# Dense layers of seven tiles after the last cross step, the cross bias inside the folded weights, and the cross weights on another DMA queue

**Trace summary.** How to read it: one execution, slowest core, us unless ns; L and a number is a source line. 1 busy time by engine, 2 the same in 40 slices (tenths; PEclk the granted TensorE clock), 3 DMA queues, 4 the chain that set the end, 5 groups by cost and what they waited for, 6 DMA issues and landing times.

```text
span 1976.6 us, 34846 instructions
## 1 busy us (share of the span) xinstructions
PE 1733.9 (88%) x10330; PEld 1455.2 (74%) x10330; DVE 1635.1 (83%) x6277; ACT 925.0 (47%) x2490; POOL 1261.4 (64%) x1112
## 2 busy tenths in 40 slices
PE   0487898999999999999999999999999999998511
PEld 0264565666666799999999999999999998665311
DVE  5578698787887349994699779959998999998897
ACT  3446557655665355555555555555555652000000
POOL 6755576665672288998799889988988992000000
PEclk9788899999999999999999999999999999999855
DMA  6676776665564258992489759958977888999996
GB/s 184 170 225 197 223 218 198 192 201 154 174 179 127 74 188 268 300 313 82 128 295 307 240 164 307 308 192 272 307 261 242 276 274 301 401 384 370 407 395 254
DMA packets 156089, 481.89 MB, mean 244 GB/s; under 512 B 22276, under 2 KB 34529, under 8 KB 155772
## 3 DMA queue, kind: packets, MB, share of 16 engines
q1 hardware_dynamic: 124394, 412.07, 60.8%
q0 software_dynamic: 19200, 61.47, 11.0%
q10 hardware_dynamic: 12306, 6.12, 1.1%
HBM read 478.04 MB, written 1.54 MB: 243 GB/s over the span
## 4 chain that ended last, share of the span: by engine, by line
PE 68%; DVE 13%; issue 8%; DMA 4%; ACT 4%; POOL 2%; SPq 0%; ACTq 0%; DVEq 0%
PE ps L1306 22%; PE ps L1317 17%; PE ps L1310 11%; PE ps L1282 8%; DVE le L810 5%; DVE full L789 3%; DMA w<-in_w 3%; PE ps L1148 3%; DVE junkv L683 3%; PE ps L1176 2%; PE ps L1244 2%; POOL x L643 1%; PE ps L1264 1%; ACT pm L926 1%; DVE w7L L798 1%
## 5 line engine op out<-in xcount | busy, mean ns | idle before, releaser
L653 POOL TENSOR_TENSOR crossL<-full,crossH 128x512 fp32r<-128x512 f32 (+1 forms) x528 | 640.7, 1229 | 172.0 <-ACT crossH L1050 166.4
L789 DVE SCALAR_TENSOR_TENSOR full<-ps,gate,wins 128x512 f32<-128x512 f32 (+3 forms) x924 | 495.5, 557 | 209.3 <-PE ps L1282 207.4
L810 DVE SCALAR_TENSOR_TENSOR le<-le,ps 128x300 f32<-128x300 f32 x1600 | 651.7, 457 | 3.7 <-DMA le<-in_le 3.6
L1317 PE MATMUL ps<-w,full 128*128 128x300 f32 x1896 | 560.2, 430 | 19.7 <-DMA w<-in_w 19.5
L1306 PE MATMUL ps<-w7H,crossH 128*128 128x300 f32 x1892 | 538.1, 302 | 0.5 <-DVE w7L L798 0.5
L1306 PE MATMUL ps<-w7L,crossH 128*128 128x300 f32 x1892 | 533.8, 300 | 0.0
L1050 ACT ACTIVATE crossH<-full 128x512 fp32r<-128x512 f32 (+1 forms) x528 | 310.4, 588 | 417.4 <-DVE full L789 335.4
L643 POOL DMA_INDIRECT x<-in_table,idx x400 | 392.8, 982 | 121.3 <-issue 115.8
L1317 PEld LDWEIGHTS ps<-w,full 128*128 128x128 f32 x1896 | 347.7, 194 | 127.1 <-DMA w<-in_w 30.4
L1306 PEld LDWEIGHTS ps<-w7L,crossH 128*128 128x128 f32 x1892 | 356.6, 189 | 12.9
L1306 PEld LDWEIGHTS ps<-w7H,crossH 128*128 128x128 f32 x1892 | 356.1, 188 | 6.8 <-DVE w7L L798 2.7
(11 more groups left out here) (100 smaller groups left out, 984.5 us busy)
## 6 DMA issues: line engine op xcount, KB each, us to landing
le<-in_le SPq DMA_DIRECT2D x320, 750.0 KB, 4.8
w<-in_w SPq DMA_DIRECT2D x521, 300.0 KB
x<-in_table,idx POOLq DMA_INDIRECT x400, 3.4
wins<-rows_out ACTq DMA_DIRECT2D x7, 640.0 KB, 4.5
stage<-in_pick SPq DMA_DIRECT2D x1, 1502.0 KB, 6.1
w<-in_w SPq DMA_DIRECT2D x2, 703.1 KB
rows_out<-qT ACTq DMA_DIRECT2D x7, 150.0 KB
h<-in_vi SPq DMA_DIRECT2D x1, 710.0 KB, 4.8
```

Source lines behind the costliest of these rows:

```text
L653: nc.gpsimd.tensor_tensor(crossL[:, p % NH, 0:n], full[:, ring(p, 0, len(active(p)))], crossH[:, p % NH, 0:n].bitcast(f32), ALU.subtract). ...
L789: last = nc.vector.scalar_tensor_tensor(full[:, ring(p, n, w)].rearrange("p (t b) -> p t b", b=P), ps[:, ABANK + BUNCH_OF[p] % 2, shared(p ...
L810: last = nc.vector.scalar_tensor_tensor(le[:, c % ZR, k % ZK, :], le[:, c % ZR, k % ZK, :], 1.0, ps[:, OUT_BANK[t], 0:EMB], ALU.mult, ALU. ...
L1317: last = nc.tensor.matmul(ps[:, ACC + SLOT[t], 0:EMB], full[:, ring(s, n, 1)], w7[:, m % WS, k, :], start=False, stop=(s == END[t] - 1))
```

**Starting point.**

| | before |
|---|---|
| median of 3 runs | 1980.37 us |
| profiled execution, its own time | 1978.49 us |
| span of its trace | 1976.6 us |
| TensorE matmul busy | 1733.9 us (88%) |
| VectorE busy | 1635.1 us (83%) |
| ScalarE busy | 925.0 us (47%) |
| GpSimd busy | 1261.4 us (64%) |
| TensorE's waits for the DMA of `w7` | 19.5 us in all, 20 times |
| moved by DMA | 481.89 MB, mean 244 GB/s |
| chain that ended last | TensorE 68%, VectorE 13%, issue 8%, DMA 4%, ScalarE 4% |

**Task.**

```python
mask = jnp.sign(jnp.sum(jnp.abs(x), axis=2))[..., None]
q1 = _attn_pool(x, mask, w1, b1, w2)
q2 = _attn_pool(x, mask, w3, b3, w4)
h = jnp.concatenate([q1, q2], axis=1) @ w5 + b5
f6 = h @ w6 + b6
iu, ju = jnp.triu_indices(E, k=1)                 # E = 300: 44850 pairs
g = (v @ v.T)[iu, ju]
cross = h[:, iu] * h[:, ju] * g
f7 = cross @ w7 + b7                              # w7 is 44850 x 300
out8 = jnp.concatenate([f6, f7], axis=1) @ w8 + b8
z = jnp.einsum('bu,bku->bk', out8, label_embedding)
...
h = jnp.concatenate([z, dense_ctx], axis=1)       # 200 + 16 numbers
h = jnp.maximum(h @ W_top1 + b_top1, 0.0)
h = jnp.maximum(h @ W_top2 + b_top2, 0.0)
y = h @ W_top3
```

**Patch.** The top units of a tile are placed no earlier than step `NSTEP + 4`, which is past the last cross step. The cross bias `b7` times the lower half of `w8` is added to the bias row of the folded weights by three more small products, and the product of `ones` and `bias`, which opened each accumulator, is gone; the first product of a tile's steps now opens it. The loads of `w7` move from SyncE's program to ScalarE's: the first five after the folded weights are copied out, the others at the head of each step, with the same waits as before.

```diff
@@ plan
             if done == KEYS:
                 zend[t] = s
-                b = s + 1
+                b = max(s, NSTEP + 3) + 1
                 for u in range(TOP):
                     b = place(("top", t, u), b) + 1
@@ SyncE
-                             (ident[:, :], t_ident), (bias[:, :], t_bias)):
+                             (ident[:, :], t_ident)):
                 sp.dma_start(dst, src).then_inc(att_in, 16)
...
-            ahead = 2 * WS - 2
             first_le = max(FROM, UNIT_AT["tail", BT - 1, TAIL - 1]) + 20
-            n, c = 0, 0
-            for s in range(-LA - ahead, LOOPS):
-                while n < len(PAIR_BEGIN) and PAIR_BEGIN[n] <= s + ahead:
-                    load_w7(n)
-                    n += 1
+            c = 0
+            for s in range(-LA, LOOPS):
@@ ScalarE
+            def load_w7(n):
+                if n >= WS:
+                    if n - WS in SPLIT_PAIRS:
+                        r = SPLIT_PAIRS.index(n - WS)
+                        if on_pool(r):
+                            act.wait_ge(low_w7_pool, low_counts(r)[0])
+                        else:
+                            act.wait_ge(low_w7_dve, low_counts(r)[1])
+                    else:
+                        act.wait_ge(summed, PAIR_END[n - WS] + 1)
+                kp = PAIR_BEGIN[n] % KT // 2
+                act.dma_start(w7[:, n % WS, :, :].rearrange("p k u -> p (k u)"), t_w7[kp, :, :]
+                             ).then_inc(w7_in[n % WS], 16)
...
+            loaded = 0
+            while loaded < WS:
+                load_w7(loaded)
+                loaded += 1
             absolutes(1, range(ROWS_FIRST, XT))
...
+            ahead = 2 * WS - 2
             for s in range(-LA, LOOPS):
+                while loaded < len(PAIR_BEGIN) and PAIR_BEGIN[loaded] <= s + ahead:
+                    load_w7(loaded)
+                    loaded += 1
                 for p in LEFT_AT.get(s, ()):
@@ TensorE, fold_weights
-                                                w8[0:k, c, :], start=(c == 0), stop=(c == 2))
+                                                w8[0:k, c, :], start=(c == 0), stop=(a > 0 and c == 2))
+                    if a == 0:
+                        for c in range(3):
+                            nc.tensor.matmul(ps[0:CH + 1, FOLD, 0:EMB], w6T[0:CH, c, EMB + 1:EMB + CH + 2],
+                                             w8[0:CH, 3 + c, :], start=False, stop=(c == 2))
@@ TensorE, add
-                    if JOIN[t] == s:
-                        if BEFORE[t] is not None:
-                            pe.wait_ge(f7_out, BEFORE[t] + 1)
-                        nc.tensor.matmul(ps[:, ACC + SLOT[t], 0:EMB], ones[:, :], bias[:, :],
-                                         start=True, stop=False)
+                    if JOIN[t] == s and BEFORE[t] is not None:
+                        pe.wait_ge(f7_out, BEFORE[t] + 1)
...
-                                                w7[:, m % WS, k, :], start=False, stop=(s == END[t] - 1))
+                                                w7[:, m % WS, k, :], start=(s == JOIN[t]), stop=(s == END[t] - 1))
```

More of the change, by code:

```diff
@@ L382, in block_of, with build @@
     return max(t - 1, 0) // PARTS
-def build(nc, t_table, t_ids, t_offs, t_le, t_w7, t_vi, t_vj, t_att, t_w5, t_w6, t_w8, t_bias,
+def build(nc, t_table, t_ids, t_offs, t_le, t_w7, t_vi, t_vj, t_att, t_w5, t_w6, t_w8,
           t_wt1, t_bt1, t_wt2, t_bt2, t_wt3, t_dense, t_ident, t_sel, t_mask, t_pick, out):
@@ L415, in build @@
         ident = sb("ident", [P, P])
-        ones = sb("ones", [1, P])
         pick = sb("pick", [P, WIN + (LEFT * 2 + 1) * P], f32r)
         unity = pick[:, WIN + LEFT * 2 * P:]
-        bias = sb("bias", [1, EMB])
         h2 = sb("h2", [P, BT, H2W])
@@ L486, in build @@
         w1row = sb("w1row", [ATT, 2, XW], at=ends["w2rep"])
-        w6T = sb("w6T", [CH + 1, 3, EMB + 1], at=ends["w7"])
+        w6T = sb("w6T", [CH + 1, 3, EMB + 1 + CH + 1], at=ends["w7"])
         assert ends["w6T"] <= ends["full"] and ends["w1row"] <= ends["bsel"] and ends["stage"] <= ends["wins"]
@@ L571, in _ @@
                 sp.dma_start(dst, src).then_inc(const_in, 16)
[L573 to L585, removed]
             def load_le(c):
@@ L623, in _ @@
         def _(pool):
-            nc.gpsimd.memset(ones[:, :], 1.0).then_inc(init_done, 1)
             nc.gpsimd.memset(padrow[:, :], PAD).then_inc(init_done, 1)
@@ L629, in _ @@
             nc.gpsimd.memset(neg_at[:, :, :], LEAST).then_inc(init_done, 1)
-            pool.wait_ge(att_in, 8 * 16)
+            pool.wait_ge(att_in, 7 * 16)
             for n in range(2 * BT):
@@ L817, in _ @@
             dve.wait_ge(wv_ready, 1)
-            dve.wait_ge(init_done, 7)
+            dve.wait_ge(init_done, 6)
             scores(0, range(ROWS_FIRST))
@@ L942, in tail_unit @@
                     if j == 0:
-                        act.wait_ge(init_done, 7)
+                        act.wait_ge(init_done, 6)
                         if t > 1:
@@ L1129, in _ @@
         def _(pe):
-            pe.wait_ge(att_in, 8 * 16)
+            pe.wait_ge(att_in, 7 * 16)
             for head in range(2):
@@ L1306, in add @@
                             nc.tensor.matmul(ps[:, ACC + SLOT[t], 0:EMB], crossH[:, s % NH, cols(n, 1)], w,
-                                             start=False, stop=False)
+                                             start=(s == JOIN[t] and w is wh), stop=False)
                     pe.wait_ge(low, split_steps(s))
@@ L1317, in add @@
                         last = nc.tensor.matmul(ps[:, ACC + SLOT[t], 0:EMB], full[:, ring(s, n, 1)],
-                                                w7[:, m % WS, k, :], start=False, stop=(s == END[t] - 1))
+                                                w7[:, m % WS, k, :], start=(s == JOIN[t]), stop=(s == END[t] - 1))
                 last.then_inc(summed, 1)
             pe.wait_ge(wv_ready, 1)
-            pe.wait_ge(init_done, 7)
+            pe.wait_ge(init_done, 6)
             pool_rows(0, range(ROUNDS))
@@ L1389, in chunks @@
         return np.concatenate([m, more], axis=0)
-    folding = np.zeros((CH + 1, 3, EMB + 1), np.float32)
+    folding = np.zeros((CH + 1, 3, EMB + 1 + CH + 1), np.float32)
     m = np.concatenate([a["L0_rec_w6"][0:CH], a["L0_rec_b6"][None], a["L0_rec_w6"][CH:]], axis=0)
-    folding[0:CH] = m.T.reshape(3, CH, EMB + 1).transpose(1, 0, 2)
+    folding[0:CH, :, 0:EMB + 1] = m.T.reshape(3, CH, EMB + 1).transpose(1, 0, 2)
+    folding[0:CH, :, EMB + 1 + CH] = a["L0_rec_b7"].reshape(3, CH).T
     folding[CH, 0, CH] = 1
@@ L1404 @@
         "w8": chunks("w8", "b8"),
-        "bias": a["L0_rec_b7"][None],
         "wt1": a["W_top1"].reshape(2, 108, HID1).transpose(1, 0, 2),
```

**Predicted.** TensorE was taken to bind the cross stage, with VectorE full from 1500 us. Savings of 18 + 2 + 3.5 + 2 - 1 = 24.5 us gave 1956 us, range 1944 to 1968.

**Outcome.** The edit saved 1.5% of the run time.

| | before | after |
|---|---|---|
| median of four runs | 1980.25 us | 1949.91 us |
| span of the trace | 1976.6 us | 1946.0 us |
| TensorE matmul busy | 1733.9 us (88%) | 1741.1 us (89%) |
| VectorE busy | 1635.1 us | 1637.9 us |
| moved by DMA | 481.89 MB | 482.02 MB |

The ratio is 0.985, with a 95% interval of 0.9837 to 0.9862: 30.3 us less. The engines' busy times are within 0.5% of those of before; the work has only moved.

The account below looks back on a forecast made before the run.

Parts of the forecast that it names:

- The dense layers of tiles 0 to 3: Run before 1500 us, where TensorE binds; moving them to the tail saves 4.5 us a tile, 18 us.
- Tile 4: Its dense layers run after 1600 us; moving them saves perhaps half of 4.5 us, counted as 2 us.
- Tile 5: Its dense layers run after 1750 us; moving them saves nothing, as transfers bind there.
- The bias products: Two instructions of some 0.3 us each where a tile joins; dropping them gives 3.5 us.
- The other queue: Takes the weights from behind the key rows; TensorE waits 19.5 us for them in all; saves 2 us.
- The tail: After the last cross step: seven chains needing 60 to 70 of 100 us fit; SyncE's output waits cost 1 us.
- The way to a slower kernel: ScalarE's waits delay high parts, blocked SyncE starves key scores: 35 us together, ending at 1991 us; chance of slower 0.04.

**Why the prediction was right, and where its sizes were off.**

The kernel took 30.3 us less, 1949.91 against 1980.25 us, and the main cause is that the dense layers of six tiles no longer stand among the cross steps in TensorE's in-order program, where they held up the work that sets the pace. The seventh tile's stood where TensorE was idle before. With them moved alone the kernel took 25.5 us less (1953.97 against 1979.44 us); moved back in the changed kernel they cost 24.4 us (1974.27 against 1949.91 us).

- **The dense layers of tiles 0 to 3, forecast at 4.5 us each, 18 us.** Moved alone they gave 4.8, 4.7, 4.1 and 5.2 us, 18.8 us (read from how much earlier VectorE's cross products start in the trace after each tile's old place), and the changed kernel's trace has steps of 4.9 to 5.4 us, with the bias of the tiles that join between them. The mechanism was right: with the wide layers done twice the progress fell back by 3.6 us for each tile, which is what the array is held longer (two layers, 3.49 us each instead of 1.71). What the forecast left out is a hand-over: after the last product TensorE waits 0.36 us for ScalarE to empty the bank.
- **Tile 4, forecast at half, 2 us.** It gave 3.7 us. VectorE was 96% busy there, but TensorE 99%.
- **Tile 5, forecast at nothing because transfers bind there.** This is the step that failed. Moving that tile's dense layers alone made the kernel 3.4 us faster (1976.21 against 1979.58 us). A busy DMA share of the stretch as a whole hid that at this very place the transfers were at 349 GB/s and VectorE idle for 6 of 40 us, VectorE having waited 5.0 us at one point for features that stood behind the chain in TensorE's program.
- **The bias products, forecast at 3.5 us.** The folding alone gave 5.1 us (1974.35 against 1979.44 us). The forecast priced a product at 0.6 us by the pace of ordinary products, which gives 3.5 us for six tiles and 4.2 for the seven that join after the first; in the trace it holds the array for 0.70 us and delays the next by about 0.1 us more. Seven times 0.8 us would be 5.7 us, but in the progress of the cross products only three joins show a step of that size (0.9 us), two show 0.3 and 0.2 us and the last two none, so how the 5.1 us come about is open in part.
- **The other queue, forecast at 2 us.** It is worth nothing that can be measured: 1974.27 against 1974.35 us with the dense layers early, and 1949.91 (ratio 0.9837 to 0.9862) against 1947.0 us (ratio 0.9823 to 0.9856) with them late. The weights land in 3.9 instead of 4.7 us and the key rows in 5.8 instead of 4.6 us, and TensorE's waits for weights are 22 us either way. The 2 us had no working behind them. The Trainium skill, "DMA: Bandwidth & Descriptors", section "Issuing engines are not separate DMA queues", says that DMAs started by different engines run on the same 16 DMA engines, and that spreading them saves no more than the time to initiate them; the trace agrees, with 396 GB/s in the full stretch before and 397 after.
- **The tail, forecast to hide seven chains, with 1 us lost to SyncE's output waits.** The seven chains took 7.9 us each and ended 38 us before the last scores were there. Nothing measurable was lost: the last tile's first key score came 30.6 us earlier and so did the end of the span. The forecast took 9 to 12 us for a chain and 60 to 70 us for seven, which is 63 to 84 us by its own figures; in the changed kernel's profile they took 55 us, as they ran back to back at a granted clock of 1.00. That is not assured: with the weights back on SyncE's queue the clock granted between 1836 and 1894 us was 0.75, TensorE stood idle for 2.25 us ahead of the fourth chain, waiting for ScalarE to write the previous tile's result, the chains from the fourth on took 10.5 to 11.6 us, and the seventh ended 27 us before the last scores. It fitted there too, and the kernel was no slower for it. SyncE's output waits, which the forecast feared for the tail, had been in the kernel before: it stood there for 30.3 us in four waits for a tile's result, the longest 10.1 us, and for 0.2 us in the changed kernel ahead of the last tile's. No trace shows that they cost time.
- **The way to a slower kernel, ScalarE held up by its new waits.** ScalarE does wait more at the head of the steps (77 us before its sums of absolutes, for the cross products), but it has the time: it is busy for 48% of the span, and TensorE's waits for it grew only inside the dense chains of the tail (from 3.4 to 9.9 us before the second wide layer), where time is free.

By medians the parts add up: 25.5 us for the dense layers, 5.1 us for the bias and nothing for the queue are 30.6 us, against 30.3 us measured. The forecast of 24.5 us was 5.8 us short: tiles 4 and 5, the bias and the first four tiles were each put too low, and the 2 us for the queue, which were not there, hid a part of that.

**What to carry to other kernels.**

In a stretch that one in-order engine binds, every microsecond of unhurried work in its program can cost a microsecond, plus the hand-overs around it, as the dense layers did (the bias products of the late joins did not); look for a later stretch in which that engine idles under another engine's work, and move the work there if its results are not needed sooner. Check that stretch's room by the length of the whole chain, hand-overs included. And where a mean says "transfers bind", look at the rates just around the piece of work: they can be low precisely because of it.

**What the runs showed of the hardware that was not expected.**

A product with one row of weights held TensorE for 0.70 us in two instructions of 300 columns; two such instructions of the ordinary 128-row products with the unsplit weights hold it for 0.51 us (2.02 us for eight, at 1661.75 us of the kernel before). So the single row was no cheaper. In the tail sixteen dense instructions took 2.07 us while the chains ran back to back, and 3.80 us after 38.3 us of idle time. The granted clock of the changed kernel in these two places is 1.00, which is 2.4 GHz, and 0.50, which is 1.2 GHz (third number from the end):

```profile
1836.00:1894.00 58.00, 38.01 (x275) 30.74 (x276) 57.62 (x299) 17.33 (x57) 0.00 (x0) 1.00 1.00 393
1933.00:1937.00 4.00, 3.43 (x15) 3.04 (x16) 0.00 (x0) 0.38 (x1) 0.00 (x0) 0.50 0.01 4
```

The Trainium skill, "TensorE: Matmul & The Clock Gate", Part 1, gives these two as the states of the clock gate, 1.2 GHz cold and 2.4 GHz busy; the two durations agree, being nearly two to one.
